# The mix stage of a token, RWKV and expert tower: another order of work, and the key norms' Newton steps on GpSimd

### Which function is being tuned?

```python
xx = jnp.pad(x, ((0, 0), (1, 0), (0, 0)))[:, :Tx] - x
mix = x + xx * time_maa_x
lo = jnp.tanh(jnp.einsum('btc,dc->btd', mix, maa_w1)).reshape(Bx, Tx, 4, 32)
lo = jnp.einsum('btgk,gkc->gbtc', lo, maa_w2)
xm = x[None] + xx[None] * (lo + time_maa)
xrg, xwa, xk, xv = (xm[0], xm[1], xm[2], xm[3])
r = xrg @ Wr.T
g = jnp.tanh(xrg @ gate_w1.T) @ gate_w2
k = xk @ Wk.T
v = xv @ Wv.T
w2 = jnp.tanh(xwa @ decay_w1.T) @ decay_w2
w = -jax.nn.softplus(-(time_decay + w2)) - 0.5
kk = k + jnp.tanh(xk @ kkk_w1.T) @ kkk_w2
kkh = kk.reshape(Bx, Tx, H, HS)
kk = (kkh / jnp.maximum(jnp.linalg.norm(kkh, axis=-1, keepdims=True), 1e-12)).reshape(Bx, Tx, C)
a = jax.nn.sigmoid(time_aaaaa + xwa @ aaa_w1.T @ aaa_w2)
ma = jax.nn.sigmoid(time_misc_a + xwa @ ma_w1.T @ ma_w2)
k = k * ma + k * a * (1.0 - ma)
mk = jax.nn.sigmoid(time_misc_k + xk @ mk_w1.T @ mk_w2)
k = k * jnp.exp(w * mk)
b = -kk * a
...
rk = (r.reshape(Bx, Tx, H, HS) * k.reshape(Bx, Tx, H, HS) * time_faaaa.reshape(H, HS)).sum(-1, keepdims=True)
```

### What does the change do?

The arithmetic stays. The square of kk is taken by ScalarE into a tile of its own. VectorE sums the squares and makes the first guess of the inverse root; the three Newton steps, twelve instructions on 32 values a partition, run on GpSimd. On every engine the order in the loop is another: norms, rates, keys and decay of slice s stand in the pass of slice s on VectorE, and only the bonus is left for the next pass; TensorE makes the running sums of slice s behind the hidden layer of slice s + 1, and ScalarE takes logarithm, sums and exponentials of slice s in the same pass. The last slice is no longer a case of its own. The first product with b waits for a semaphore that b sets, where it waited for the one of the decay product.

```diff
@@ -60,11 +60,16 @@
     chain(dve.tensor_tensor(y, y, t, ALU.mult))
-def inverse_sqrt(dve, chain, y, t, v):
+def inverse_sqrt_guess(dve, chain, y, t, v):
     i32 = mybir.dt.int32
     chain(dve.tensor_scalar(t.bitcast(i32), v.bitcast(i32), 1, None, ALU.logical_shift_right))
-    chain(dve.tensor_scalar(y.bitcast(i32), t.bitcast(i32), -1.0, float(0x5F3759DF), ALU.mult, ALU.add))
+    return dve.tensor_scalar(y.bitcast(i32), t.bitcast(i32), -1.0, float(0x5F3759DF), ALU.mult, ALU.add)
+def inverse_sqrt(dve, chain, y, t, v):
+    chain(inverse_sqrt_guess(dve, chain, y, t, v))
     for _ in range(3):
         newton(dve, chain, y, t, v)
...
@@ -540,18 +547,32 @@
             for w in range(2):
                 pool.memset(tri[0:T, w, T:P], 0.0).then_inc(tri_set, 1)
+            chain = Chain(pool, pool_link)
+            def roots(s):
+                pool.wait_ge(guess_ready, s + 1)
+                for n in range(3):
+                    chain(pool.tensor_tensor(rt[:], rn[:], rn[:], ALU.mult))
+                    chain(pool.tensor_tensor(rt[:], rt[:], ss[:], ALU.mult))
+                    chain(pool.tensor_scalar(rt[:], rt[:], -0.5, 1.5, ALU.mult, ALU.add))
+                    last = pool.tensor_tensor(rn[:], rn[:], rt[:], ALU.mult)
+                    if n < 2:
+                        chain(last)
+                last.then_inc(root_ready, 1)
             def products(s, half, par):
                 pool.wait_ge(cum_ready, s + 1)
                 wait(pool, scan_out[par], STORE * half)
                 pool.tensor_tensor(scan[:, par, :, SCAN_Q, :], q_raw[:, par], cum[:, 0], ALU.mult).then_inc(q_scaled, 1)
-                pool.wait_ge(wm_ready, s + 1)
+                pool.wait_ge(b_ready, s + 1)
                 pool.tensor_tensor(scan[:, par, :, SCAN_B, :], b_raw[:], cum[:, 1], ALU.mult)
                 pool.tensor_tensor(scan[:, par, :, SCAN_A, :], kk[:, par], cum[:, 2], ALU.mult)
                 pool.wait_ge(k3_ready, s + 1)
                 pool.tensor_tensor(scan[:, par, :, SCAN_K, :], k2[:], cum[:, 1], ALU.mult).then_inc(scan_ready, 1)
             for s in range(SLICES):
+                roots(s)
                 products(s, s // 2, s % 2)
         @block.tensor
@@ -631,11 +652,8 @@
             low1(0)
             low2(0, range(4))
             hidden(0)
+            low1(1)
             for s in range(SLICES):
-                if s >= 1:
-                    cumulate(s - 1, (s - 1) % 2)
-                if s < LAST:
-                    low1(s + 1)
                 tile(s, 0)
                 if s < LAST:
                     low2(s + 1, range(3))
@@ -643,7 +661,9 @@
                 if s < LAST:
                     low2(s + 1, (3,))
                     hidden(s + 1)
-            cumulate(LAST, LAST % 2)
+                cumulate(s, s % 2)
+                if s + 2 < SLICES:
+                    low1(s + 2)
         @block.scalar
         def _(act):
@@ -693,40 +713,43 @@
                     last = act.copy(sums[:, w], ps_cum[w])
                 last.then_inc(cum_read, 1)
-            def wide(s):
+            def squares(s, par):
+                act.wait_ge(kk_ready, s + 1)
+                act.activation(sq[:], kk[:, par], ACT.Square, bias=0.0).then_inc(sq_ready, 1)
+            def logs(s):
                 chain.done += 1
                 act.wait_ge(act_link, chain.turns + chain.done)
                 wait(act, wm_ready, s)
                 act.activation(ls[:], sig[:], ACT.Ln, bias=0.0).then_inc(ls_ready, 1)
+            def exps(s):
                 act.wait_ge(cum_read, s + 1)
                 wait(act, scan_ready, s)
                 act.activation(cum[:, 0], sums[:, 0], ACT.Exp, scale=-RATE, bias=0.0)
                 act.activation(cum[:, 1], sums[:, 0], ACT.Exp, scale=RATE, bias=0.0)
                 act.activation(cum[:, 2], sums[:, 1], ACT.Exp, scale=-RATE, bias=0.0).then_inc(cum_ready, 1)
+            def decays(s):
                 act.wait_ge(wm_ready, s + 1)
                 act.activation(wm[:], wm[:], ACT.Exp, bias=0.0).then_inc(decay_ready, 1)
             act.wait_ge(w_in, 16 * len(MIX_WEIGHTS))
             lows(0)
             hiddens(0)
+            lows(1)
             for s in range(SLICES):
-                if s >= 1:
-                    copy_sums(s - 1)
-                if s < LAST:
-                    lows(s + 1)
-                if s == LAST:
-                    sig_az(s - 1, (s - 1) % 2)
-                    wide(s - 1)
                 tiles(s, s // 2, s % 2)
-                if 1 <= s < LAST:
-                    sig_az(s - 1, (s - 1) % 2)
-                    wide(s - 1)
+                sig_az(s, s % 2)
+                squares(s, s % 2)
                 if s < LAST:
                     hiddens(s + 1)
-            sig_az(LAST, LAST % 2)
-            copy_sums(LAST)
-            wide(LAST)
+                logs(s)
+                copy_sums(s)
+                exps(s)
+                if s + 2 < SLICES:
+                    lows(s + 2)
+                decays(s)
         @block.vector
         def _(dve):
@@ -765,36 +788,38 @@
                 wait(dve, scan_ready, s - 1)
                 dve.tensor_tensor(kk[:, par], ps_kkk.rearrange("p (t e) -> p t e", t=ST), k_raw[:, par], ALU.add).then_inc(kk_ready, 1)
-            def wide_1(s, par):
+            def norms(s):
+                dve.wait_ge(sq_ready, s + 1)
+                chain(dve.tensor_reduce(per_head(ss), heads(sq[:]), AX_X, ALU.add))
+                chain(dve.tensor_scalar(ss[:], ss[:], TINY, None, ALU.max))
+                inverse_sqrt_guess(dve, chain, rn[:], rt[:], ss[:]).then_inc(guess_ready, 1)
+            def rates(s, par):
+                dve.wait_ge(ls_ready, s + 1)
+                chain(dve.scalar_tensor_tensor(out=ls[:], in0=ls[:], scalar=-0.5, in1=neg[:, par], op0=ALU.add, op1=ALU.subtract))
+                dve.tensor_tensor(wm[:], ls[:], mam_k[:, par, :, 1, :], ALU.mult).then_inc(wm_ready, 1)
+                dve.tensor_tensor(t0[:], q_raw[:, par],
+                                  faaaa[:].unsqueeze(1).to_broadcast([P, ST, E]), ALU.mult)
+            def keys(s, par):
                 a, ma = za_sig[:, par, :, 1, :], mam_k[:, par, :, 0, :]
-                dve.wait_ge(kk_ready, s + 1)
-                chain(dve.tensor_tensor(t0[:], kk[:, par], kk[:, par], ALU.mult))
-                chain(dve.tensor_reduce(per_head(ss), heads(t0[:]), AX_X, ALU.add))
-                chain(dve.tensor_scalar(ss[:], ss[:], TINY, None, ALU.max))
-                inverse_sqrt(dve, chain, rn[:], rt[:], ss[:])
+                chain(dve.scalar_tensor_tensor(out=t1[:], in0=ma, scalar=1.0, in1=a, op0=ALU.subtract, op1=ALU.mult))
+                chain(dve.tensor_tensor(t1[:], ma, t1[:], ALU.subtract))
+                wait(dve, scan_ready, s)
+                chain(dve.tensor_tensor(k2[:], k_raw[:, par], t1[:], ALU.mult))
+                dve.wait_ge(root_ready, s + 1)
                 chain(dve.tensor_tensor(heads(kk[:, par]), heads(kk[:, par]),
                                         per_head(rn).unsqueeze(3).to_broadcast([P, ST, HEADS, HS]), ALU.mult))
-                wait(dve, scan_ready, s)
-                dve.wait_ge(z_read, ST * (s + 1))
                 dve.scalar_tensor_tensor(out=b_raw[:], in0=kk[:, par], scalar=-1.0,
-                                         in1=a, op0=ALU.mult, op1=ALU.mult)
-                chain(dve.scalar_tensor_tensor(out=t1[:], in0=ma, scalar=1.0, in1=a, op0=ALU.subtract, op1=ALU.mult))
-                chain(dve.tensor_tensor(t1[:], ma, t1[:], ALU.subtract))
-                chain(dve.tensor_tensor(k2[:], k_raw[:, par], t1[:], ALU.mult))
-            def wide_2(s, par):
-                dve.wait_ge(ls_ready, s + 1)
-                chain(dve.scalar_tensor_tensor(out=ls[:], in0=ls[:], scalar=-0.5, in1=neg[:, par], op0=ALU.add, op1=ALU.subtract))
-                dve.tensor_tensor(wm[:], ls[:], mam_k[:, par, :, 1, :], ALU.mult).then_inc(wm_ready, 1)
-                chain(dve.tensor_tensor(t0[:], q_raw[:, par],
-                                        faaaa[:].unsqueeze(1).to_broadcast([P, ST, E]), ALU.mult))
-            def wide_3(s, par):
+                                         in1=a, op0=ALU.mult, op1=ALU.mult).then_inc(b_ready, 1)
+            def decayed(s):
                 dve.wait_ge(decay_ready, s + 1)
                 dve.tensor_tensor(k2[:], k2[:], wm[:], ALU.mult).then_inc(k3_ready, 1)
+            def bonuses(s, par):
                 dve.wait_ge(k3_ready, s + 1)
                 chain(dve.tensor_tensor(t0[:], t0[:], k2[:], ALU.mult))
                 chain(dve.tensor_reduce(per_head(rk), heads(t0[:]), AX_X, ALU.add))
@@ -806,26 +831,22 @@
             shift(0)
             mixes(0, range(4))
             shift(1)
+            mixes(1, range(3))
             for s in range(SLICES):
-                if s >= 2:
-                    wide_3(s - 2, s % 2)
-                if s >= 1:
-                    wide_1(s - 1, (s - 1) % 2)
-                if s == LAST:
```

(62 more changed lines are left out.)

### What does the profiler show before the change?

One profiled execution on the slowest core, in us unless ns is written; L12 is line 12 of the kernel. 1 busy time (PEld: TensorE's weight loads), 2 busy tenths in 40 slices (PEclk: granted clock), 3 DMA queues, 4 the chain that ended last, 5 costly groups with the idle time before them and its releaser, 6 DMA issues. The chain is left out here.

```text
span 1345.7 us, 17050 instructions
## 1 busy us (share of the span) xinstructions
PE 1065.3 (79%) x4544; PEld 758.6 (56%) x4544; DVE 950.4 (71%) x2036; ACT 394.9 (29%) x809; POOL 567.8 (42%) x613
## 2 busy tenths in 40 slices
PE   7999994988878377777777743732899999999994
PEld 6888883655555222222222213532688888888884
DVE  2666766588898779999999977868545555554531
ACT  2333331355666400000000001320444434444431
POOL 0000000011132379999999966623942323333221
PEclk9999996888889689999999986765899999999998
DMA  3222222011111163311333014110454334423112
GB/s 110 78 86 86 77 87 73 8 40 47 40 39 71 71 80 47 47 29 19 47 47 47 8 42 169 63 39 0 176 157 126 91 71 115 118 64 87 32 25 75
DMA packets 108390, 91.91 MB, mean 68 GB/s; under 512 B 55396, under 2 KB 100072, under 8 KB 108200
## 3 DMA queue, kind: packets, MB, share of 16 engines
q1 hardware_dynamic: 91944, 78.54, 20.7%
q0 software_dynamic: 7680, 10.49, 4.7%
q10 hardware_dynamic: 8704, 2.10, 1.0%
HBM read 68.83 MB, written 24.38 MB: 69 GB/s over the span
## 5 line engine op out<-in xcount | busy, mean ns | idle before, releaser
L1736 PE MATMUL ps_ffn<-ffn_w,ffn_xT 128*128 x960 | 235.9, 395 | 3.1 <-DVE ffn_xT L1829 3.1
L1736 PEld LDWEIGHTS ps_ffn<-ffn_w,ffn_xT 128*128 128x128 f32 x960 | 176.5, 190 | 41.1 <-issue 4.1
L978 PE MATMUL ps_scan<-scan_outer,ident 128*128 128x512 f32 x256 | 138.2, 622 | 76.0 <-DVE scan_outer L990 76.0
L1008 DVE TENSOR_TENSOR scan_prod<-ps_scan,scan_vec 128x1024 f32<-128x1024 f32 x128 | 155.3, 1213 | 3.8 <-PE ps_scan L978 3.6
L1835 DVE TENSOR_TENSOR ffn_hid_f<-ps_ffn,ffn_silu 128x512 f32<-128x512 f32 x80 | 55.2, 690 | 127.1 <-PE ps_ffn L1736 75.1
L978 PEld LDWEIGHTS ps_scan<-scan_outer,ident 128*128 128x128 f32 x256 | 43.7, 190 | 160.0 <-DVE scan_outer L990 143.3
L975 PE MATMUL ps_scan<-scan_kv,ident 128*128 128x512 f32 x256 | 132.3, 598 | 0.5 <-POOL scan_kv L932 0.5
L932 POOL TENSOR_TENSOR scan_kv<-scan_vec 128x1024 f32<-128x1024 f32 x64 | 128.8, 2013 | 1.1 <-DMA scan_vec<-scan_rows 0.8
L1756 PE MATMUL ps_ffn<-ffn_w,ffn_hid 128*128 x320 | 122.7, 417 | 2.1 <-DVE ffn_hid L1839 1.1
L1347 ACT ACTIVATE out_sq<-out_yc 128x512 f32<-128x512 f32 x8 | 5.0, 630 | 364.0 <-DVE out_yc L1392 364.0
L1685 POOL TENSOR_TENSOR ffn_words<-ident 128x1 f32<-128x1 f32 x40 | 9.7, 242 | 229.1 <-DVE ffn_y_out L1845 220.8
(11 more groups left out here) (366 smaller groups left out, 2236.2 us busy)
## 6 DMA issues: line engine op xcount, KB each, us to landing
raw<-in_w SPq DMA_DIRECT2D x27, 1024.0 KB, 5.1
scan_vec<-scan_rows SPq DMA_DIRECT2D x28, 320.0 KB, 7.3
tok_xT_in<-in_xT SPq DMA_DIRECT2D x32, 256.0 KB, 2.8
tok_x_in<-in_x SPq DMA_DIRECT2D x32, 256.0 KB, 2.7
scan_rows<-mix_scan SPq DMA_DIRECT2D x8, 768.0 KB, 3.7
scan_rows<-mix_v_raw SPq DMA_DIRECT2D x8, 256.0 KB, 2.1
scan_rows<-mix_scan SPq DMA_DIRECT2D x8, 256.0 KB, 2.2
y_rows<-scan_y ACTq DMA_DIRECT2D x32, 64.0 KB, 5.1
```

What stands on the lines that cost most here:

```text
L978: pe.matmul(ps[:, h, :], c.ident[:], outer[:, h, :], start=False, stop=True, skip_group_check=True).then_inc(added[h], 1)
L1008: dve.tensor_tensor(prod[:, tau % 4, h].rearrange("p m (i e) -> p m i e", e=GC), state, vecs, ALU.mult).then_inc(prod_ready[h], 1)
L1736: last = pe.matmul(ps_up[:, s % 2, m, :], xT[:, t % 2, a, k, :], w13[:, bass.ds(slots[t], 1), m, b, k, h * HN:(h + 1) * HN].rearrange("p o ...
```

### How long did it take before?

| | us |
|---|---|
| time, median of 3 runs (lowest, highest) | 1350.35 (1346.93, 1353.33) |
| the profiled execution, its own time | 1347.46 |
| its span in the trace | 1345.7 |
| TensorE busy over the span | 1065.3 (79%) |
| VectorE busy over the span | 950.4 (71%) |
| ScalarE busy over the span | 394.9 (29%) |
| GpSimd busy over the span | 567.8 (42%) |
| mix stage: first kk sum to last kk sum | 260.6 to 449.2 |
| mix stage: issue of the last store of its products | 467.7 |
| scan stage: its first loads | 472.3 |

### What was expected?

VectorE was taken to bound the mix stage, TensorE next; 5.0 us less 2 us saves 3.0 a slice, 7 x 3.0 = 21 us plus 2 us for the tail: 1350 - 23 = 1327 us, range 1307 to 1341 us.

### What happened to the run time?

The kernel now needs 3.4% less time.

The kernel after takes 1303.66 us (median of 4 runs, 1302.83 to 1306.15) beside 1351.84 us for the kernel before on the same chip: ratio 0.9658, 95% interval 0.9626 to 0.9691. One of the four executions of the kernel before fell out with 2718.19 us and is left out of the ratio; the other three took 1346.93, 1350.35 and 1353.33 us. The span of the profiled execution falls from 1345.7 to 1301.8 us, 43.9 us.

A forecast was written before the change was run, and what follows sets the result against it.

The forecast's parts named there:

- Pricing the order at one wait less 2 us for contention: Mix stage: the order ends the 1.61 us logarithm wait; 2 us of 5.0 given back for contention and late Newton steps.
- the victims that the forecast named: Mix stage, VectorE: last key products, decay product and next slice's mixes would fall beside GpSimd's products; within the 2 us.
- That VectorE sets the pace: Mix stage: VectorE sets the slice time, busy 21.89 us of a 25 us stretch, TensorE 21.00, GpSimd 4.19.
- What leaves VectorE, 0.72 + 2.68 + 1.61 us: Each slice: square, twelve Newton instructions and the wait for the logarithm leave VectorE, together 5.0 us.
- Taking 26.9 us for every slice: Mix stage: kk sums follow each other at 26.9 us, falling to 23.9; seven intervals save 7 x 3.0 = 21 us.
- The tail, 2 us less: Last slice's tail: a three-engine chain of about the same length, 2 us saved for its shorter VectorE part.
- TensorE's 22.6 us a slice as the next bound: Mix stage: TensorE at this clock needs about 22.6 us a slice, just below the forecast 23.9 us.
- The slower side, each Newton step held up by a VectorE instruction: GpSimd: twelve steps each waiting 0.69 us take over 8 us; slice about 28 us, kernel 1358 us; slower 0.05.

The follow-up runs named there:

- two swaps: Kernel before with VectorE's shift ahead of its log-decay product and ScalarE's hidden layers of slice s + 1 ahead of its logarithm and exponentials: 1362.72 us, ratio 1.0129.

### Why was the prediction too cautious?

The forecast was 1327 us, 23 us less, with a range down to 1307; measured were 1303.66 us. Its direction was right and its size half of what came.

**The main cause.** The gain of about 46 us (ratio 0.9658) is mostly the new order of all engines together. With the square and the Newton steps put back on VectorE the new order alone took 1316.42 us beside 1345.83 us (0.9778, 0.9750 to 0.9807), and the time from one sum kk to the next fell from 26.9 to 22.0 us. The offload of these two is worth the remaining 1.2%, 1.4 us a slice, in the new order only; in the old order it gave nothing (1.0017, 0.9996 to 1.0037). Over four middle slices the order made VectorE's unchanged 194 instructions 10.0 us shorter in all and its idle time 7.4 us shorter; moving 53 of them away then took off another 12.0 us of work and gave 6.5 us back as waiting.

**Pricing the order at one wait less 2 us for contention: the step that failed.** The forecast took 3.4 us a slice for the work that leaves VectorE and 1.61 us for a wait that the order ends, and gave back 2 us for contention and late Newton steps. So the order was credited with 1.61 us a slice at most. Measured, the order took 4.9 us off a slice, and of the 3.4 us of the offload only 1.4 came out as time.

The contention had the wrong sign in the sum. New collisions and waits did come in a middle slice, 2.13 us for the Newton steps, 0.98 us on the scaling of kk and 0.17 us on one add, 3.3 us in all. But the collisions of the old kernel went at the same time: 1.97 us on the two mix instructions, 1.07 us on the decay product, 0.23 us on the bonus, 3.3 us in all. They were in the old trace, and the sum carried them on into the new kernel. Of the victims that the forecast named, the decay product took 0.68 us, and the mixes of the next slice, which have one input in PSUM, 477 ns each beside GpSimd's products, where they had taken 479. Net the slice lost about 5.0 us by these terms and 5.75 us by the trace, not 3.0.

That is how VectorE's time adds up, not what each part is worth alone. With GpSimd's products replaced by fills that read nothing, in both kernels, the new kernel's stretch from the first kk to the last was still 40.2 us shorter, where it is 44.2 with them. So ending the collisions is not by itself the gain: without them the old order still waited for TensorE and ScalarE.

**That VectorE sets the pace: half right.** It is the busiest engine of the old stretch, but it did not set the pace alone. With the collisions taken away in the old order its busy time in the stretch fell by 21.8 us and the stretch by 10.4; with the offload in the old order it fell by as much and the stretch stayed (188.6 to 189.0 us), because VectorE waited for the Newton steps and the logarithm instead. In the new kernel its instructions follow each other with hardly a wait but that for GpSimd (8.5 of 11.4 us of idle time over four slices); there TensorE is already busy 81.21 of 86.10 us.

**What leaves VectorE, 0.72 + 2.68 + 1.61 us: right as work, not as time.** The instructions are gone, and the wait for the logarithm is gone from the middle slices. As time the first two terms are worth 1.4 us a slice, as said.

**Taking 26.9 us for every slice: it hid the last pass.** The middle slices took 27.25 us before, the interval before the last kk 31.6 us, with TensorE waiting 8.7 us for ScalarE and ScalarE 6.6 us for VectorE. After the change that interval is 15.7 us, while the first one went from 19.6 to 21.0 us. The two together gave 51.2 - 36.6 = 14.6 us of the 44.2 us, where the forecast had 2 x 3.0. That the removed special pass is the reason is read from the waits and not shown. In the old order with two swaps, removing that pass brought the last kk 10.1 us forward and the last store not at all. In the change itself the part behind the last kk grew by 1.3 us only.

**The tail, 2 us less: wrong.** From the last kk to the last store it was 19.8 us instead of 18.5, so 1.3 us more; the scaling of the last kk waited 1.5 us for the Newton steps and took 1.66 instead of 0.69 us.

**TensorE's 22.6 us a slice as the next bound: wrong.** That was its busy time at a granted clock of 0.87 to 0.91, between waits. When it waited less the clock rose to 0.98 and the same matmuls took 20.3 us; a slice of 20.6 us would have been impossible by that bound.

**The slower side, each Newton step held up by a VectorE instruction: half right.** The forecast's upper case was that each of the twelve small steps on GpSimd is held up by a VectorE instruction. Beside VectorE's instructions with two SBUF inputs a step took 0.53 to 0.68 us instead of 0.22 to 0.25, but in a middle slice only six of the twelve met one: from the first to the last it was 6.0 us and not over 8, and VectorE had about 4 us of other work to put beside them.

**Why no single part does it.** In the old order moving VectorE's shift of slice s + 2 ahead of the log-decay product gave 7 us, because the collisions moved to its neighbours and a wait for the exponential took the place of the one for the logarithm. (The shift makes the differences of neighbouring tokens and the first mix from them.) Taking away all collisions shortened VectorE's work by 21.8 us and the stretch by only 10.4 us; VectorE then waited 14.3 us for TensorE instead of 4.6, and TensorE 19.4 us for ScalarE's hidden layers. Moving the shift and those hidden layers, without the rest, made the kernel 15 us slower: ScalarE waited 38.3 us for TensorE. What was not isolated is which of the moves of the whole order unlocks this ring of waits.

### What carries over to other kernels?

When engines pass each other buffers in a loop, judge an order as one whole: here the offload alone gave nothing and paid 1.2% once the order had changed, and a pair of swaps cost 15 us. When work is moved away from a collision, subtract the old collision as well as adding the new one, and remember that another wait may stand right behind it. Look at the first and last pass apart from the mean slice. TensorE's busy time at a lowered granted clock was no floor: 22.8 us a slice at 0.87 became 20.3 at 0.98.

### What did the hardware show?

A VectorE instruction with two inputs in SBUF was held up beside a GpSimd product: the scaling of kk took 1.67 us beside one and 0.69 us when GpSimd only filled the same array with zeros. A sum over SBUF with one input took 0.69 us beside a product, and a mix with one input in PSUM was not lengthened (477 ns). The Trainium skill, SBUF — State Buffer, section "Who interferes with whom", says that an instruction of VectorE with two SBUF inputs contends with a GpSimd instruction that reads SBUF and not with one that only writes; the traces agree. The hold-up goes both ways: a Newton step on 32 values a partition took 0.24 us alone on GpSimd and up to 0.68 us beside VectorE. A product that GpSimd began 0.16 us behind VectorE's decay product took 1.65 us instead of 1.27, and the decay product its 0.68 us.

Such collisions need not be on the path: 21.8 us of lengthened instructions in the old kernel were worth 10.4 us of its stretch.
